# Second half of the tokens: expert layers spread, the last three experts tile by tile, two tiles finished and stored apart

**Profiler page.** The page is one execution under the profiler, slowest core; times in us unless marked ns, Lnnn a source line. Parts: engine busy times, 40 slices in busy tenths (PEclk is TensorE's granted clock), DMA queues, the critical chain, the costliest instruction groups (busy, mean ns, idle before and its releaser), DMA issues.

```text
span 133.7 us, 2594 instructions; the slowest of 8 cores (131.8 to 133.7 us)
## 1 busy us (share of the span) xinstructions
PE 122.6 (92%) x897; PEld 115.3 (86%) x897; DVE 93.2 (70%) x308; ACT 88.4 (66%) x233; POOL 51.2 (38%) x82
## 2 busy tenths in 40 slices
PE   6529999999999999999999999999999999999920
PEld 6539979888799999999999989988999899899920
DVE  0433797509587879677887899898754589945591
ACT  3003936688777899889895876876949656477600
POOL 5300300520124565555647465445402283066321
PEclk9999999999999999999999999999999999999998
DMA  4899997800000000000000000000000000001001
GB/s 95 125 282 315 298 298 180 224 2 0 0 7 2 0 0 0 5 0 0 0 0 7 0 0 2 0 5 2 0 0 0 0 5 0 0 0 43 4 0 39
DMA packets 7501, 6.49 MB, mean 49 GB/s; under 512 B 544, under 2 KB 6720, under 8 KB 7488
## 3 DMA queue, kind: packets, MB, share of 16 engines
q1 hardware_dynamic: 7488, 6.32, 18.0%
HBM read 6.06 MB, written 0.26 MB: 47 GB/s over the span
## 4 chain that ended last, share of the span: by engine, by line
PE 81%; DMA 6%; DVE 4%; issue 3%; ACT 2%; POOLq 1%; POOL 1%; SPq 0%; DVEq 0%; ACTq 0%
PE bank L485 15%; PE bank L486 15%; PE bank L487 15%; PE bank L733 9%; PE bank L577 6%; DMA work<-in_w_qkv 6%; PE bank L546 5%; PE bank L762 3%; PE bank L779 3%; PE bank L593 2%; DVE wu_lo L1118 2%; PE bank L534 1%; PE bank L556 1%; PE bank L702 1%; PE bank L701 1%
## 5 line engine op out<-in xcount | busy, mean ns | idle before, releaser
L401 POOL TENSOR_SCALAR work<-work,row_inv 128x512 f32<-128x512 f32 (+3 forms) x32 | 17.0, 536 | 17.4 <-DVE row_inv L1181 17.4
L902 ACT ACTIVATE work<-work,neg_max 128x512 f32<-128x512 f32 (+3 forms) x32 | 17.7, 555 | 8.6 <-DVE neg_max L1173 8.5
L733 PE MATMUL bank<-w,vu 128*128 128x128 f32 x120 | 17.0, 279 | 0.0
L976 ACT ACTIVATE vu<-bank,b 128x256 f32<-128x256 f32 x32 | 14.2, 473 | 4.0 <-PE bank L487 3.9
L1173 DVE CUSTOM_DVE_ANT_0 work<-bank,work 128x512 f32<-128x512 f32 (+3 forms) x32 | 14.9, 482 | 2.1 <-POOL work L392 1.5
L733 PEld LDWEIGHTS bank<-w,vu 128*128 128x128 f32 x120 | 15.2, 191 | 0.3
L1339 DVE SCALAR_TENSOR_TENSOR late<-bank,cw,late 128x128 f32<-128x128 f32 x38 | 10.9, 344 | 3.7 <-PE bank L733 3.6
L386 POOL TENSOR_TENSOR rstd<-var_eps,half_power 128x2 f32<-128x2 f32 (+1 forms) x7 | 5.3, 756 | 20.6 <-DVE var_eps L1092 20.5
L1118 DVE TENSOR_TENSOR p_lo<-bank,p_hi 128x384 fp32r<-128x384 f32 (+2 forms) x26 | 12.2, 492 | 1.1 <-ACT p_hi L914 1.0
L577 PE MATMUL bank<-ident,work 128*128 128x128 f32 x80 | 11.7, 275 | 0.0
L392 POOL TENSOR_SCALAR_AFFINE_SELECT work<-work 128x512 f32<-128x512 f32 x8 | 5.1, 639 | 16.3 <-DVE work L1164 16.3
(11 more groups left out here) (162 smaller groups left out, 377.4 us busy)
## 6 DMA issues: line engine op xcount, KB each, us to landing
vu<-in_w_qkv SPq DMA_DIRECT2D x4, 512.0 KB, 11.2
work<-in_w_qkv SPq DMA_DIRECT2D x2, 512.0 KB, 8.8
late<-in_eW SPq DMA_DIRECT2D x1, 960.0 KB
w<-in_eW SPq DMA_DIRECT2D x1, 960.0 KB
late<-in_w_out SPq DMA_DIRECT2D x1, 512.0 KB, 13.6
x_in<-in_x SPq DMA_DIRECT2D x1, 256.0 KB, 3.3
out<-late SPq DMA_DIRECT2D x2, 128.0 KB, 2.6
late<-in_sW SPq DMA_DIRECT2D x1, 64.0 KB
```

What stands on the lines that cost most here:

```text
L401: g.tensor_scalar(probs(u, c), probs(u, c), row_inv[:, c:c + 1], 1.0, ALU.mult, ALU.mult).then_inc(s["row_normed"], 1)
L733: last = mm(YE_BANK[k % len(YE_BANK)][:, tile(t)], hidden[:, e, tile(t)], w2[:, e, :], start=True, stop=True)
L902: a(probs(u, c), probs(u, c), ACT.Exp, bias=neg_max[:, c:c + 1], scale=-1.0, accum_out=row_sum[:, c:c + 1]).then_inc(s["row_exped"], 1)
L976: a(hidden[:, e, 0:w], HID_BANK[k % len(HID_BANK)][:, 0:w], ACT.Relu, bias=b1[:, e:e + 1]).then_inc(s["hid_ready"], 1)
```

**Starting point.**

| | before |
|---|---|
| time, median of 3 (lowest to highest) | 135.58 us (135.44 to 135.95) |
| span of the profiled execution, slowest core (its whole device time is not listed apart) | 133.7 us |
| spans of the eight cores | 131.8 to 133.7 us |
| PE busy, whole span | 92% |
| PE / DVE / POOL busy in 120 to 125 us | 5.00 / 2.44 / 2.42 us |
| PE / DVE / POOL busy in 125 to 130 us | 3.00 / 4.52 / 1.46 us |
| one weighed add of a tile on DVE (L1339, mean of 30 late ones) | 344 ns |

**Computes.**

```python
x = x + layernorm(attention(layernorm(x)))     # 8 heads of 128, 512 tokens, with a lookahead term
y = layernorm(x)
shared = relu(y @ sW1 + sb1) @ sW2 + sb2
probs = softmax(y @ router_W + router_b)       # 15 experts
cw = probs where among the 3 largest of the token, else 0
h = relu(einsum('nd,edh->neh', y, eW1) + eb1)  # every expert for every token
ye = einsum('neh,ehd->ned', h, eW2) + eb2
x = x + layernorm(shared + einsum('ned,ne->nd', ye, cw))
```

**Change tried.**

- The second half's nine remaining first layers stand ahead of experts 1, 2, 3, 5, 6, 8, 9, 10 and 11.
- Of the second half, ScalarE and GpSimd take experts 1, 4, 6 and 8 instead of 1, 4, 7 and 10, and `add_shared` comes after expert 11 instead of 13.
- Experts 12, 13 and 14 run tile by tile, each output in a bank of its own: all three for tile 2, then expert 12 for tile 3, the statistics of tile 2, experts 13 and 14 for tile 3, the statistics of tile 3.
- GpSimd makes the inverse roots of both tiles and then tile 2's result; VectorE makes tile 3's. SyncE stores tile 2 and then tile 3, each with its own transfer.

```diff
@@ -110,10 +110,12 @@
 
 
 HID_LAG = 8
-ADD_SHARED = 13
+ADD_SHARED = 11
 MAKE_RESULT = 0
-
-SHARED = [(0, 1, 4, 7, 10), (1, 4, 7, 10)]
+HID_SLOTS = [1, 2, 3, 5, 6, 8, 9, 10, 11]
+BY_TILE = 3
+
+SHARED = [(0, 1, 4, 7, 10), (1, 4, 6, 8)]
 
 
 def ffn_steps():
@@ -130,20 +132,25 @@
 
     hidden = [("hidden", 1, e) for e in [E, *range(E)]]
     for e in range(E):
-        steps.append(("expert", 0, e))
+        steps += [("expert", 0, (e, t)) for t in range(*HALVES[0])]
         steps += [(stage, n, 0) for stage, n in after_expert.get(e, [])]
         if e >= HID_LAG:
             steps.append(hidden.pop(0))
     steps.append(("finish", 0, 0))
-    for e in range(E):
-        if hidden:
+    for e in range(E - BY_TILE):
+        if e in HID_SLOTS:
             steps.append(hidden.pop(0))
-        steps.append(("expert", 1, e))
+        steps += [("expert", 1, (e, t)) for t in range(*HALVES[1])]
         if e == MAKE_RESULT:
             steps.append(("result", 0, 0))
         if e == ADD_SHARED:
             steps.append(("add_shared", 1, 0))
-    return steps + [("finish", 1, 0)]
+    assert not hidden
+    first, last = range(*HALVES[1])
+    steps += [("expert", 1, (e, first)) for e in range(E - BY_TILE, E)]
+    steps += [("expert", 1, (E - BY_TILE, last)), ("tile_stats", 1, first)]
+    steps += [("expert", 1, (e, last)) for e in range(E - BY_TILE + 1, E)]
+    return steps + [("tile_stats", 1, last), ("tile_result", 1, first), ("tile_result", 1, last)]
 
 
 
@@ -154,9 +161,12 @@
                    [("hidden", 0, 4), ("hidden", 0, 5)]]
 FFN_STEPS = ffn_steps()
 HIDDEN_ORDER = [(n, e) for stage, n, e in sum(LAST_UNIT_STEPS, []) + FFN_STEPS if stage == "hidden"]
-EXPERT_ORDER = [(n, e) for stage, n, e in FFN_STEPS if stage == "expert"]
+YE_ORDER = [(n, *which) for stage, n, which in FFN_STEPS if stage == "expert"]
+SHARED_TILES = [(n, e, t) for n, e, t in YE_ORDER if e in SHARED[n]]
+OWN_TILES = [(n, e, t) for n, e, t in YE_ORDER if e not in SHARED[n]]
+EXPERT_ORDER = [(n, e) for n, e, t in YE_ORDER if t == HALVES[n][0]]
 SHARED_ORDER = [(n, e) for n, e in EXPERT_ORDER if e in SHARED[n]]
-OWN_ORDER = [(n, e) for n, e in EXPERT_ORDER if e not in SHARED[n]]
+TAIL = [(n, e, t) for n, e, t in YE_ORDER if n and e >= E - BY_TILE]
 HALF_TILES = NT // 2
 W1_PARTS = 4
 
@@ -266,8 +276,19 @@
         VALUES_A = [0, 2, 4, 5, 6, 7, 15]
         HID_BANK = [b_la, *b_rows]
         YE_BANK = [*b_pt, b_att]
+        TAIL_BANK = [b_u, b_q, *HID_BANK, YE_BANK[EXPERT_ORDER.index((1, E - BY_TILE)) % len(YE_BANK)]]
         b_tokens = [b_pt[1], b_q]
         b_tail = [b_u, b_q]
+
+        def output_bank(n, e, t):
+
+            if (n, e, t) in TAIL:
+                return TAIL_BANK[TAIL.index((n, e, t))]
+            return YE_BANK[EXPERT_ORDER.index((n, e)) % len(YE_BANK)]
+
+        def outputs_made(n, e, t):
+
+            return YE_ORDER.index((n, e, t if (n, e, t) in TAIL else HALVES[n][1] - 1)) + 1
 
         def value_bank(k):
             return bank[VALUE_BANK[k]]
...
@@ -351,12 +372,16 @@
             sp.dma_start(b2[E:EA, :], s_b2.rearrange("(a n) -> a n", a=1)).then_inc(s["ffn_loaded"], 16)
             sp.dma_start(rw[:, 0:E], router_w).then_inc(s["ffn_loaded"], 16)
             sp.dma_start(rb[:, :], router_b.partition_broadcast(P)).then_inc(s["rb_loaded"], 16)
-            for n, (lo, hi) in enumerate(HALVES):
-
-                sp.wait_ge(s["result_ready"], n + 1)
-                sp.dma_start(ov[:, lo:hi, :], result[:, lo:hi, :]).then_inc(s["stored"], 16)
-
-            sp.wait_ge(s["stored"], 16 * len(HALVES))
+            lo, hi = HALVES[0]
+
+            sp.wait_ge(s["result_ready"], 1)
+            sp.dma_start(ov[:, lo:hi, :], result[:, lo:hi, :]).then_inc(s["stored"], 16)
+            for t, ready in zip(range(*HALVES[1]), ("first_ready", "last_ready")):
+
+                sp.wait_ge(s[ready], 1)
+                sp.dma_start(ov[:, t, :], result[:, t, :]).then_inc(s["stored"], 16)
+
+            sp.wait_ge(s["stored"], 16 * 3)
 
 
         @block.gpsimd
@@ -438,17 +463,18 @@
                 w = weighed[:, HALF_TILES * (k % 2):HALF_TILES * (k % 2 + 1), :]
                 g.tensor_tensor(shared[:, lo:hi, :], shared[:, lo:hi, :], w, ALU.add).then_inc(s["shared_added"], 1)
 
-            def make_result(n):
-
-                lo, hi = HALVES[n]
-
-                pool.wait_ge(s["rstd_made"], norms[0])
+            made = [0]
+
+            def make_result(lo, hi, rooted, ready):
+
+                pool.wait_ge(s["rstd_made"], rooted)
                 for t in range(lo, hi):
                     last = g.tensor_scalar(normed[:, t, :], ffn[:, t, :], mv[:, t, 0:1], rstd[:, t:t + 1], ALU.subtract, ALU.mult)
                 last.then_inc(s["ffn_normed"], 1)
-
-                pool.wait_ge(s["ffn_normed"], 1)
-                g.tensor_tensor(result[:, lo:hi, :], normed[:, lo:hi, :], x1[:, lo:hi, :], ALU.add).then_inc(s["result_ready"], 1)
+                made[0] += 1
+
+                pool.wait_ge(s["ffn_normed"], made[0])
+                g.tensor_tensor(result[:, lo:hi, :], normed[:, lo:hi, :], x1[:, lo:hi, :], ALU.add).then_inc(s[ready], 1)
 
             inverse_root(0, NT)
 
@@ -472,9 +498,13 @@
                 elif stage == "x1_turned":
                     join_turned(n)
                 elif stage == "result":
-                    make_result(n)
-                elif stage == "expert" and e in SHARED[n]:
-                    add_shared(n, e)
+                    make_result(*HALVES[0], norms[0], "result_ready")
+                elif stage == "tile_stats":
+                    inverse_root(e, e + 1)
+                elif stage == "tile_result" and e == HALVES[1][0]:
+                    make_result(e, e + 1, norms[0] - 1, "first_ready")
+                elif stage == "expert" and e[0] in SHARED[n] and e[1] == HALVES[n][1] - 1:
+                    add_shared(n, e[0])
 
 
         @block.tensor
@@ -718,20 +748,26 @@
                 mm3(HID_BANK[k % len(HID_BANK)][:, 0:w], w1_hi[:, e, :], w1_lo[:, e, :], y_hi[:, tile(lo, hi)], y_lo[:, tile(lo, hi)])\
                     .then_inc(s["hid_made"], 1)
 
-            def output_layer(n, e):
-                lo, hi = HALVES[n]
-                k = EXPERT_ORDER.index((n, e))
-
-                pe.wait_ge(s["hid_ready"], HIDDEN_ORDER.index((n, e)) + 1)
-                if k >= len(YE_BANK):
-                    before = EXPERT_ORDER[k - len(YE_BANK)]
-                    if before in SHARED_ORDER:
-                        pe.wait_ge(s["ye_weighed"], HALF_TILES * (SHARED_ORDER.index(before) + 1))
+            def output_tile(n, e, t):
+                lo, hi = HALVES[n]
+                if t == lo:
+
+                    pe.wait_ge(s["hid_ready"], HIDDEN_ORDER.index((n, e)) + 1)
+                users = [which for which in YE_ORDER[:YE_ORDER.index((n, e, t))]
+                         if which[:2] != (n, e) and output_bank(*which) is output_bank(n, e, t)]
+                if users and (t == lo or (n, e, t) in TAIL):
+                    if users[-1] in SHARED_TILES:
+                        pe.wait_ge(s["ye_weighed"], SHARED_TILES.index(users[-1]) + 1)
                     else:
-                        pe.wait_ge(s["ye_added"], HALF_TILES * (OWN_ORDER.index(before) + 1))
-                for t in range(hi - lo):
-                    last = mm(YE_BANK[k % len(YE_BANK)][:, tile(t)], hidden[:, e, tile(t)], w2[:, e, :], start=True, stop=True)
-                last.then_inc(s["ye_made"], 1)
+                        pe.wait_ge(s["ye_added"], OWN_TILES.index(users[-1]) + 1)
+                if (n, e, t) == TAIL[0]:
+
+                    pe.wait_ge(s["bias_moved"], len(HALVES))
+                if (n, e, t) == TAIL[2]:
+
+                    pe.wait_ge(s["hid_ready"], len(HIDDEN_ORDER))
+                mm(output_bank(n, e, t)[:, tile(t - lo)], hidden[:, e, tile(t - lo)], w2[:, e, :], start=True, stop=True)\
+                    .then_inc(s["ye_made"], 1)
 
             def ffn_step(stage, n, e):
                 if stage == "att_tokens":
...
@@ -1316,60 +1351,54 @@
                 wait_step()
                 v.tensor_tensor(cw[:, lo:hi, 0:E], gates[:, lo:hi, 0:E], others[:, lo:hi, 0:E], ALU.subtract).then_inc(s["cw_ready"], 1)
 
-            def add_expert(n, e):
-                lo, hi = HALVES[n]
-                k, ye = OWN_ORDER.index((n, e)), EXPERT_ORDER.index((n, e))
-                first = k == 0 or OWN_ORDER[k - 1][0] != n
-                if first:
+            def add_tile(n, e, t):
+                made, weight = output_bank(n, e, t)[:, tile(t - HALVES[n][0])], cw[:, t, e:e + 1]
+                if t not in written:
 
                     dve.wait_ge(s["cw_ready"], n + 1)
 
-                dve.wait_ge(s["ye_made"], ye + 1)
-                for t in range(lo, hi):
-                    made, weight = YE_BANK[ye % len(YE_BANK)][:, tile(t - lo)], cw[:, t, e:e + 1]
-                    if first:
```

(91 more changed lines are left out.)

**Effect.** Change in run time: +1.2%.

The changed kernel takes 137.25 us (median of 4, 137.08 to 137.50) against 135.51 us of the kernel before beside it: a ratio of 1.0116, 95% interval 1.008 to 1.0152, slower by 1.74 us. The profiled execution took 137.09 us and its span is 135.3 us, 133.7 us before.

A forecast was written before the change was run, and what follows sets the result against it. TensorE was taken to bound the second half up to about 126.5 us and VectorE the rest. The end's terms, 0.8 + 0.6 + 0.4 - 0.1 = 1.7 us, led to 137.3 us, range 136.3 to 138.0 us.

The forecast's parts named there:

- Expert 11 reaches VectorE no earlier: Start of VectorE's tail: TensorE's work ahead of expert 11 stays the same, so its first add comes at the same time.
- Tile by tile the last inverse root comes 0.8 us later: VectorE's tail: waiting adds and split statistics end tile 3's inverse root 0.8 us later than before.
- the first term: VectorE's last adds: taken tile by tile, each waits for its predecessor; three such places lose some 0.35 us.
- The term of the statistics: VectorE's tail: two blocks of about 0.7 us each instead of one of 0.9 us lose about 0.45 us.
- GpSimd's result for tile 2: After tile 3's root: GpSimd's scaling and add take 1.3 us with the hand-over, 0.6 us more than before.
- A second store issue: SyncE's queue: tile 3's store waits behind tile 2's, costing another 0.4 us, less 0.1 us for smaller transfers.
- The other way: Tile 2's work fits VectorE's waits, two stores land sooner: 135.8 us or no change; chances 0.06 faster, 0.11 within 0.5%.

**Why the prediction was right.**

The forecast was 137.3 us, in a range of 136.3 to 138.0 us; measured were 137.25 us, 1.16% slower than the kernel before. **The main cause: the change lengthens the end, where VectorE, GpSimd and the store follow one another, in the order of VectorE's work and by GpSimd's result, and gains nothing ahead of it.** From expert 11's first add on VectorE to the end it took 7.13 us before and 8.94 us after. With the tiles of the last experts alternating again, joint statistics, and both results made by VectorE, while the spread of the first layers and the two stores stayed, the kernel took 135.45 us against 135.74 us of the kernel before beside it.

- *Expert 11 reaches VectorE no earlier, so the spread gives nothing.* Right. With the spread alone put into the kernel before, it took 135.55 us against 135.60 us (ratio 0.9994, interval 0.9983 to 1.0004), and from expert 11's first add to the end of the last variance it was 3.38 us in both. TensorE ends its last product at 127.66 us in the changed kernel, and VectorE adds the last output at 129.78 us: outputs that come earlier, in banks of their own, only lie longer. One count of the prediction was wrong: from that add on VectorE has eight weighed adds and two adds of the shared sum, not ten weighed adds and the shared sum; it is the same work in both kernels, so nothing followed from it.
- *Tile by tile the last inverse root comes 0.8 us later, 0.35 us by adds that wait for one another and 0.45 us by a second block of statistics.* The mechanism was right, the first term was half of what it measured. VectorE's stretch, from expert 11's first add to the end of the last variance, grew from 3.38 to 4.50 us. With only the adds put back in turn it was 3.77 us, and the kernel took 136.62 us: so 0.73 us hang on the adds and 0.39 us on the statistics. The add was put at 0.38 us from one start to the next on the same tile, against 0.26 us in turn, at three places; it is 0.45 us, 0.57 us in all. About 0.12 us more lies at a fourth place, which was not counted: tile 3's statistics start 0.38 us after its last add, where in turn statistics start 0.26 us after the last add. The term of the statistics was a rounded one (two blocks of an estimated 0.7 us instead of 0.9 us are 0.5 us, not 0.45 us); the blocks took 0.68 and 0.70 us. A root for one tile also takes less than one for two (from the variance's end to the root's 0.64 us and 0.79 us), so the last root came 0.97 us later in all. The Trainium skill, page "VectorE: DVE Perf Modes", section "The DRAIN you can't avoid", says that the next operation does not start before the pipe is empty, that one which is not held starts earlier, and that in its measurement of eight copies a semaphore after each costs nothing extra. The trace agrees that an operation can start earlier: alternating adds start 0.26 us apart though each takes 0.34 us. It does not bear out a free semaphore for these adds: ones that wait for the add just before them start 0.45 us apart.
- *GpSimd's result for tile 2 makes the store 0.6 us later than VectorE's results did.* Right: from the last root to the issue of the store it was 0.75 us before and 1.35 us after. With VectorE making both results and nothing else changed back it was 0.41 us, and the kernel took 136.39 us, 0.86 us less. Tile 2's statistics are ready 1.5 us ahead of tile 3's (variances at 129.39 and 130.86 us), but GpSimd takes both roots first, so the lead is not used. No run put tile 2's result between the two roots; by an estimate from these rows it would be done at 131.4 us (1.33 us behind its root's end at 130.06 us), and tile 3's root, which now starts at 130.94 us, would wait for it.
- *A second store issue costs 0.4 us, less 0.1 us for smaller transfers.* Right by the trace: the queue was busy for 0.82 us instead of 0.39 us, and the end then came 0.19 us sooner, 0.24 us in all; no row stood behind the 0.1 us. By the times it is not shown: with a single store instead of two the kernel took 137.19 us, which cannot be told from 137.25 us. Where VectorE's first result released the first store 0.41 us behind the root, two stores cost nothing. No run stored tile 3 first: its result was done at 132.08 us, 0.75 us ahead of tile 2's, so by an estimate from these rows that order would have hidden one issue of 0.4 us.
- The terms as measured: 0.97 + 0.60 + 0.43 - 0.19 = 1.81 us by the trace, 1.74 us by the times, against 1.7 us forecast. That they meet so closely is in part luck: the adds cost 0.38 us more than forecast and the statistics 0.06 us less, the shorter root gave 0.15 us back, which the forecast did not have, and the second store cost 0.06 us less.
- *The other way, the first tile's work hidden in VectorE's waits for TensorE.* It did not happen: behind expert 11's adds VectorE does not wait for TensorE any more. Its last waits in the changed kernel, 0.99 and twice 0.19 us, lie before experts 9, 10 and 11.

**What to carry to other kernels.**

Before work is spread or cut into finer pieces, mark the last point at which the late engine still waits for the early one; what comes sooner behind that mark gives nothing. Two independent sums that take turns hide each other's latency; in a tail that one engine bounds, finishing one of them first pays only if its lead is used, here by a result and a store that leave before the other's statistics are done. That last part is argued: every run here that finished one tile first left the lead unused. Look at what each queue has in front of the piece that is to leave early: a helper that first serves the later piece turns the lead into a new wait.

**What the runs showed of the hardware that was not expected.**

- An add on VectorE that waits for the one before it on the same engine starts 0.45 us after it (0.36 us of work and 0.09 us until it runs); one that waits only for the add two before it starts 0.26 us after its predecessor. For the last three experts of two tiles, taking the adds tile by tile instead of in turn cost 0.73 us in the trace.
- GpSimd's power over 128x1 took 0.56 to 0.58 us and over 128x2 0.71 to 0.73 us; its add over 128x128 0.45 us and over 128x256 0.73 or 0.74 us.
- VectorE's last operation on tile 3, both tensors in SBUF, took 0.48 us where GpSimd's scaling had begun 0.10 us before, and 0.35 us in a run with one root for both tiles, where both began together; GpSimd's scaling then took 0.94 us instead of 0.80 us. The Trainium skill, page "SBUF — State Buffer", section "Who interferes with whom", says that a VectorE instruction with two SBUF inputs contends with a GpSimd instruction that reads SBUF, and its section "Terms" says that the shared port pair is held for the full instruction and that the loser is blocked fully. The trace agrees that one of the two is longer, by 0.13 or 0.14 us, but not that VectorE's waits until GpSimd's 0.80 us are over; no run here isolated this.
- Issuing one store of 128 KB or of 64 KB kept SyncE's queue for about 0.4 us alike.
